# Two widths of rounds in a mixture-of-experts stage, and one-hot rows made by two engines

**Trace summary.** One profiled execution on the slowest core, in us unless ns is written; L12 is line 12 of the kernel. 1 busy time (PEld: TensorE's weight loads), 2 busy tenths in 40 slices (PEclk: granted clock), 3 DMA queues, 4 the chain that ended last, 5 costly groups with the idle time before them and its releaser, 6 DMA issues.

```text
span 622.3 us, 14610 instructions
## 1 busy us (share of the span) xinstructions
PE 588.5 (95%) x3649; PEld 513.3 (82%) x3651; DVE 435.7 (70%) x1017; ACT 360.9 (58%) x603; POOL 386.6 (62%) x435
## 2 busy tenths in 40 slices
PE   2899999999999899899999999999999999999994
PEld 1678788888778787789899898999989889889983
DVE  6878888877698976576766667666675767567541
ACT  5456676757432223466666666766666666576751
POOL 5835777646629787736576566656646666466634
PEclk9999999999799999999999999999999999999998
DMA  7611323256734267789999999989998999989856
GB/s 294 201 35 63 111 81 127 102 204 243 250 95 63 35 152 186 165 270 224 264 250 240 274 215 256 258 218 290 225 284 216 245 276 230 272 223 257 197 75 76
DMA packets 57295, 120.52 MB, mean 194 GB/s; under 512 B 7344, under 2 KB 8496, under 8 KB 56752
## 3 DMA queue, kind: packets, MB, share of 16 engines
q0 software_dynamic: 22720, 55.06, 40.7%
q1 hardware_dynamic: 34544, 65.10, 32.0%
HBM read 88.42 MB, written 36.96 MB: 201 GB/s over the span
## 4 chain that ended last, share of the span: by engine, by line
PE 64%; DVE 4%; DMA 4%; POOL 2%; issue 1%; POOLq 0%; ACT 0%; DVEq 0%; SPq 0%; ACTq 0%
PE sps_gu L212 7%; PE sps_gu L214 7%; PE sps_gu L213 7%; PE sps_t L212 5%; PE sps_t L213 4%; PE sps_t L214 4%; PE sps_y L214 4%; PE sps_y L212 4%; PE sps_y L213 4%; PE sps_cols L1182 3%; PE sps_table L214 3%; PE sps_table L213 3%; PE sps_table L212 3%; PE sps_rank L1182 2%; DVE r_hot L1500 2%
## 5 line engine op out<-in xcount | busy, mean ns | idle before, releaser
L1473 DVE TENSOR_TENSOR wl<-raw,wh 128x1024 fp32r<-128x1024 f32 x96 | 117.2, 1221 | 20.4 <-ACT wh L1308 14.6
L1308 ACT ACTIVATE wh<-raw 128x1024 fp32r<-128x1024 f32 x96 | 101.3, 1055 | 0.0
L1039 POOL DMA_INDIRECT out<-r_oh,scatter x32 | 54.5, 1702 | 47.0 <-ACT spare_tiles L1372 27.2
L212 PE MATMUL sps_gu<-s_xth,wh 128*128 128x256 f32 (+1 forms) x256 | 76.3, 298 | 1.1 <-issue 1.0
L214 PE MATMUL sps_gu<-s_xth,wl 128*128 128x256 f32 (+1 forms) x256 | 75.8, 296 | 0.0
L213 PE MATMUL sps_gu<-s_xtl,wh 128*128 128x256 f32 (+1 forms) x256 | 75.8, 296 | 0.0
L1039 POOL DMA_INDIRECT out<-r_rank,scatter x16 | 25.9, 1619 | 59.9 <-ACT r_oh L1372 40.6
L1016 POOL DMA_INDIRECT spare_tiles<-hb_dram,gather x48 | 49.3, 1026 | 19.7 <-issue 14.3
L212 PEld LDWEIGHTS sps_gu<-s_xth,wh 128*128 128x128 f32 x256 | 48.5, 190 | 4.6 <-issue 3.0
L213 PEld LDWEIGHTS sps_gu<-s_xtl,wh 128*128 128x128 f32 x256 | 48.5, 190 | 1.0
L214 PEld LDWEIGHTS sps_gu<-s_xth,wl 128*128 128x128 f32 x256 | 48.6, 190 | 0.0
(11 more groups left out here) (402 smaller groups left out, 1847.9 us busy)
## 6 DMA issues: line engine op xcount, KB each, us to landing
raw<-in_experts_w SPq DMA_DIRECT2D x192, 256.0 KB
craw<-in_ctx_w SPq DMA_DIRECT2D x4, 1024.0 KB, 7.8
out<-hb_dram SPq DMA_DIRECT2D x4, 1024.0 KB, 13.1
out<-both POOLq DMA_DIRECT2D x13, 256.0 KB, 4.2
both<-hb_dram SPq DMA_DIRECT2D x10, 256.0 KB, 5.3
spare_tiles<-hb_dram SPq DMA_DIRECT2D x6, 256.0 KB, 6.3
spare_tiles<-hb_dram,gather POOLq DMA_INDIRECT x48
sraw<-in_sg SPq DMA_DIRECT2D x1, 512.0 KB
```

Source lines behind the costliest of these rows:

```text
L212: pe.matmul(acc, left_hi, right_hi, start=start, stop=False)
L1039: pool.indirect_dma_start(m.out, bass.IndirectOffsetOnAxis(ap=sidx[0:n, j:j + 1], axis=0), e_y[j][0:n], None, compute_op=ALU.add).then_inc ...
L1308: nc.scalar.activation(m.wh[:, b, ROWS[part]], m.raw[:, b, ROWS[part]], ACT.Copy).then_inc(e_hi[b][part], 1)
L1473: dve.tensor_tensor(m.wl[:, b, ROWS[part]], m.raw[:, b, ROWS[part]], m.wh[:, b, ROWS[part]].bitcast(F32), ALU.subtract).then_inc(e_lo[b][p ...
```

**Old kernel.**

- median of 3 runs: 622.38 us
- profiled execution, its own time: 624.09 us
- its span, first to last instruction: 622.3 us
- PE busy: 588.5 us (95%)
- DVE, ACT, POOL busy: 435.7, 360.9, 386.6 us
- mean granted TensorE clock: 0.991
- HBM: 201 GB/s over the span

**Reference program.**

```
h = rmsnorm(layernorm(x)) * norm_w
scores = softmax(h @ gate_w.T)                  # 2048 tokens x 32 experts
topk_w, topk_ids = top_k(scores, 4); topk_w /= sum(topk_w)
routed[t] = sum over the 4 experts e of t: topk_w * ((silu(g) * u) @ w2[e]),  g, u = split(h[t] @ w13[e])
shared = silu(h @ shared_gate) * (h @ shared_up) @ shared_down
out = x + h' + routed + shared                  # h' is the residual, inner width 256
```

**Change tried.** Three things change.

1. The first eight turns are narrow: small block 240 columns (tiles 128 + 112 rows), large block 272 (128 + 128 + 16 rows). They take the first eight experts with at most 240 tokens and the first eight with 257 to 272. The other turns keep 256 and 320 and take what is left. The loop over the turns becomes: turn 0, loop 1 to 6, turn 7, turn 8, loop 9 to last - 1, last turn.
2. The assignment on DVE in rounds 3 to 6 of pass 2 gets more operations (16 more in round 3, one more in round 4, five more or moved in round 5, one more in round 6), and `TABLED` goes from 8 to 9. The table of turns has 76 entries a row for 64.
3. POOL makes the row one-hots of k = 0 and 1 only. Those of k = 2 and 3 are made by ACT: an activation Abs of (value - column), then Relu of (1 - distance), each 128x128, at the end of each ACT round.

```diff
-MAX_TURNS = E2
+NARROW_SMALL = 2 * P - P // 8
+NARROW_LARGE = 2 * P + P // 8
+NARROW = 8
+MAX_TURNS = E2 + 6
-WIDTH = (SMALL, LARGE)
-ROWS_OF = (P, P, P, P, P // 2)
+WIDTH = ((NARROW_SMALL, NARROW_LARGE), (SMALL, LARGE))
+ROWS_OF = ((P, NARROW_SMALL - P, P, P, NARROW_LARGE - 2 * P), (P, P, P, P, LARGE - 2 * P))
-        TABLED = 8
+        BY_POOL = 2
+        TABLED = 9
...
-                    for k in range(K):
+                    for k in range(BY_POOL):
                         row = nc.gpsimd.tensor_scalar(hot[:, g % 2 * K + k, 0:P], m.iota_row[:], sel[:, 2, g, k:k + 1], None, ALU.is_equal)
...
             def table(g):
                 pe.wait_ge(s["hot_rows"], g + 1)
+                pe.wait_ge(s["hot_rows_act"], g + 1)
...
-                        mm = three_products(pe, e_gu[o][:, 0:WIDTH[b]], m.wh[:, b, c, f], m.wl[:, b, c, f], e_xth[b][:, c], e_xtl[b][:, c],
+                        mm = three_products(pe, e_gu[o][:, 0:n], m.wh[:, b, c, f], m.wl[:, b, c, f], e_xth[b][:, c, 0:n], e_xtl[b][:, c, 0:n],
...
-            step(0, first=True)
-            with pe.Fori(1, turns - 1) as turn:
-                step(turn)
-            step(turns - 1, last=True)
+            step(0, 0, 0, 0, first=True)
+            with pe.Fori(1, NARROW - 1) as turn:
+                step(turn, 0, 0, 0)
+            step(NARROW - 1, 0, 0, 1)
+            step(NARROW, 0, 1, 1)
+            with pe.Fori(NARROW + 1, turns - 1) as turn:
+                step(turn, 1, 1, 1)
+            step(turns - 1, 1, 1, 1, last=True)
...
+            def row_hots(g):
+                act.wait_ge(s["selected"], 1)
+                wait(act, s["table"], (g - 1) * K)
+                for k in range(BY_POOL, K):
+                    nc.scalar.activation(hot[:, g % 2 * K + k, 0:P], m.iota_row[:], ACT.Abs, bias=sel[:, 2, g, k:k + 1], scale=-1.0).then_inc(s["distance"], 1)
+                for k in range(BY_POOL, K):
+                    act.wait_ge(s["distance"], g * (K - BY_POOL) + k - BY_POOL + 1)
+                    row = nc.scalar.activation(hot[:, g % 2 * K + k, 0:P], hot[:, g % 2 * K + k, 0:P].bitcast(F32), ACT.Relu, bias=m.ones[:, 0:1], scale=-1.0)
+                row.then_inc(s["hot_rows_act"], 1)
...
                     nc.scalar.activation(y[y_slot(i - 2)], y_bank(i - 2)[:], ACT.Copy).then_inc(s["y"], 1)
+                for g in hots_of(i):
+                    row_hots(g)
...
                 if i == 3:
                     dve.tensor_scalar(many, row[:, 1, :], float(SMALL + P), None, ALU.is_ge)
+                    dve.tensor_scalar(near_small, row[:, 1, :], float(NARROW_SMALL + P - 1), None, ALU.is_le)
...
+                    dve.tensor_tensor_scan(nth_small, near_small, row[:, 3, :], 0.0, ALU.add, ALU.add)
...
+                    k_(dve.tensor_tensor(length, length, near_small, ALU.subtract))
+                    dve.tensor_tensor(large, large, near_large, ALU.subtract)
...
+                    k_(dve.tensor_tensor(length, length, near_large, ALU.subtract))
```

More of the change, by code:

```diff
@@ L1010, in _, with gather @@
             pool.wait_ge(s["base"], 16 * RING)
-            def gather(j, turn):
+            def gather(j, turn, wide=0):
                 pool.wait_ge(e["gi"], 5 * turn + j + 1)
@@ L1023, in meets, with add @@
                 return last >= first
-            def add(j, turn, unless=None):
+            def add(j, turn, wide=0, unless=None):
                 pool.wait_ge(e["si"], 5 * turn + j + 1)
@@ L1171, in g2, with turned_rows @@
                 mm.then_inc(s["g2"], 1)
-            def turned_rows(j, turn):
+            def turned_rows(j, turn, wide=0):
                 pe.wait_ge(e_gx[j], 16 * (turn + 1))
@@ L1177, in turned_rows @@
                     pe.wait_ge(s["y"], LATE + 1)
-                n = ROWS_OF[j]
+                n = ROWS_OF[wide][j]
                 if n < P:
@@ L1225, in _, with gate_up @@
             turns = number_of_turns(pe, m.tab2)
-            def gate_up(b, turn, between=(), downs=False):
-                k = 2 * turn + b
+            def gate_up(b, turn, wide, between=(), downs=False):
+                k, n = 2 * turn + b, WIDTH[wide][b]
                 first = isinstance(k, int) and k == 0
@@ L1245, in gate_up, with down @@
                         for j in TILES[0]:
-                            down(j, turn)
+                            down(j, turn, wide)
                     if place == 2:
-                        for j, of in between:
-                            turned_rows(j, of)
-            def down(j, turn):
+                        for j, *of in between:
+                            turned_rows(j, *of)
+            def down(j, turn, wide):
                 b = BLOCK[j]
@@ L1403, in step @@
                     weights(0, "rows_b", turn + 1)
-                high_a(1, 0, turn)
-                silu(1, 1, turn)
+                high_a(1, 0, turn, wide)
+                silu(1, 1, turn, wide)
                 if not last:
-                    high_rows(0, turn + 1)
-                    high_rows(1, turn + 1)
+                    high_rows(0, turn + 1, ahead)
+                    high_rows(1, turn + 1, ahead)
                     weights(1, "rows_c", turn)
-                high_a(1, 1, turn)
+                high_a(1, 1, turn, wide)
                 if not last:
                     columns = columns_of(act, m.tab2, 0, turn)
-                    scaled(0, columns[0], turn)
-                    scaled(1, columns[1], turn)
-            step(0, first=True)
-            with act.Fori(1, turns - 1) as turn:
-                step(turn)
-            step(turns - 1, last=True)
+                    scaled(0, columns[0], turn, wide)
+                    scaled(1, columns[1], turn, wide)
+            step(0, 0, 0, 0, first=True)
+            with act.Fori(1, NARROW - 1) as turn:
+                step(turn, 0, 0, 0)
+            step(NARROW - 1, 0, 0, 1)
+            step(NARROW, 0, 1, 1)
+            with act.Fori(NARROW + 1, turns - 1) as turn:
+                step(turn, 1, 1, 1)
+            step(turns - 1, 1, 1, 1, last=True)
             columns = columns_of(act, m.tab2, 1, turns - 1)
             for j, column in zip(TILES[1], columns):
-                scaled(j, column, turns - 1, final_bank(j))
+                scaled(j, column, turns - 1, 1, final_bank(j))
         @block.vector
@@ L1555, in _ @@
             many = blk[:, 7]
+            near_large, near_small = (ranked[:, 3 * MAX2 + 4 * E2 + 8 + r * E2:3 * MAX2 + 4 * E2 + 8 + (r + 1) * E2] for r in range(2))
+            nth_large, nth_small = blk[:, 9], blk[:, 10]
+            narrow, narrow_slot, narrow_large = (ranked[:, 3 * MAX2 + 6 * E2 + 8 + r:3 * MAX2 + 6 * E2 + 9 + r] for r in range(3))
             n_large = ahead[:, E2 - 1:E2]
@@ L1574, in _ @@
                     dve.tensor_tensor_scan(ahead, large, row[:, 3, :], 0.0, ALU.add, ALU.add)
+                    dve.scalar_tensor_tensor(out=slot, in0=narrow, scalar=float(-4 * P), in1=slot, op0=ALU.mult, op1=ALU.add)
                     k_(dve.tensor_tensor_scan(upto, length, row[:, 3, :], 0.0, ALU.add, ALU.add))
```

226 lines of the change are left out of this document (127 added, 99 removed).

**Estimate beforehand.** PE was taken to bound the routed stage, with DVE close behind it in pass 2. 624.09 - 9.8 + 5.0 = 619.3 us for the profiled execution, 1.7 above the median: 617.6 us; 8-in-10 range 611.0 to 623.5.

**Outcome.** Faster: a run takes 1.1% less time than it did.

The changed kernel takes 613.65 us (median of four runs, 613.43 to 617.37) where the kernel before takes 621.15 beside it: ratio 0.9892, 95% interval 0.9852 to 0.9932. Run again on another chip (the last experiment) it gives 614.55 against 620.17, ratio 0.9910 (0.9895 to 0.9925). It is faster by about one per cent. Every ratio here is formed from the executions of a comparison as a whole and need not equal the quotient of the two medians. The profiled execution has a time of 617.37 us and a span of 615.6; the kernel before had 624.09 and 622.3.

What follows compares the result with a forecast made beforehand.

Steps and rivals of the forecast that it cites:

- rival 1: Pass 2 loses nothing: DVE regains its lag, ACT's one-hots cost nothing, POOL's wait goes; 611.7 us, chance 0.20.
- Narrow turns, -9.8: Routed stage: cheaper 240- and 272-column matmuls, less 0.1 for the partial tile, save 1.2 us in each of eight turns.
- Rival 2: Routed stage: 240-column matmuls save nothing, paced by their weight loads, with pass 2 as forecast; 620.2 us, chance 0.16.
- Rival 4: Routed stage: fp32r matmuls under 256 columns are a different, slower kind of work; +43 us, so 660, chance 0.03.
- The rest of the turn at 0: Routed stage: transfers, ACT's weight conversions and POOL's work have room in the shorter turns; costed at 0.
- Pass 2, +5.0: PE's ledger over rounds 5 to 14, with DVE's longer assignment and ACT's program order, sums to +4.8, taken as +5.0.
- mechanism of the odd rounds: Pass 2: ACT's one-hots wait for table matmuls, delaying silu, the high half and DVE; PE stands 0.9 to 1.0 us.
- ACT's order: Pass 2: silu queued behind waiting one-hots costs PE +1.0 us in round 5 and +0.9 each in rounds 11 and 13.
- POOL's relief: Pass 2, round 14: POOL has two fewer one-hots for the last tile, so PE's wait for it goes; -0.9 us.
- Rival 3: Pass 2: ACT's program order stalls PE in every round, not only the odd ones; 629.6 us, chance 0.06.
- Rival 5: ACT: Abs or Relu needs an activation table switch before silu in 16 places; +16 us, so 634, chance 0.03.
- TABLED = 9: Pass 2: round 8 loses the 1.56 us stand and turn-table matmuls (-2.6 us); round 9 gets +1.0 for those matmuls.

Runs made afterwards that it cites:

- 160-column run: Changed kernel with gate_up of the small block in narrow turns multiplying only 160 of its 240 columns, products of the other 80 left out; 616.94 us, one execution.
- POOL all: Changed kernel with all four row one-hots of a tile back on POOL; 612.38 us against 619.85, ratio 0.9880.
- ACT later: Changed kernel with ACT's row one-hots written after the high half of t2 in the next round; 609.01 us against 619.85, ratio 0.9837.

**Why the prediction was right.**

I forecast 617.6 us, 0.992 of 622.38; it is 613.65, and 0.9892 by the ratio, inside the range of 611.0 to 623.5. The time alone doesn't speak for my forecast: it lies just under the 614 to 621 that I gave it and just over the 609.5 to 613.5 of rival 1. The marks decide, since pass 2 lost 5.07 us, which rival 1 excludes. For the profiled executions I forecast a gain of 4.8 us and it is 6.7, 1.9 more. The narrow turns gave 1.3 of that more than I had put down, and the turns of the kernel before had in its profiled execution an excess of 1.1 that no narrow turn explains; against this the changed kernel's pass 2 began 0.4 later. Point by point:

- *What bounds.* PE, in both stages. Right: every narrow turn is full of PE work, and wide turns bring the old time back.
- *Number of turns.* 16, eight narrow. Right: the grouped matmuls show 64 per line at each of the four widths.
- *Narrow turns, -9.8.* Measured -11.1 (wide turns against narrow ones, mark to mark) and -11.3 by the times. The prices of the matmuls were right to a nanosecond: 0.112 for 240 columns as forecast, 0.125 for 272 where I had 0.126, 1.35 us a turn. The mis-sized term is the partial tiles, for which I took 0.1 us a turn away. Instead the transposes of 112 rows are 0.04 cheaper than those of 128, and those of 16 rows 0.03 cheaper than those of 64, and the turn gains 1.42.
- *Rival 2, nothing from 240 columns.* It fell as a time, and the floor it rests on exists, at 0.111 us; 240 columns are about where it begins. The Trainium skill, "TensorE: Matmul & The Clock Gate", section "LDWEIGHTS (loading the stationary operand)", puts a load at columns / 1.2 ns, 107 ns for 128; the 160-column run shows matmuls at 111.5 ns with such loads, 4 ns above it. That the loads are what sets it is argued from this agreement and the difference of the recorded loads; no run here changed the load alone.
- *Rival 4, another kind of work below 256 columns.* Fell.
- *The rest of the turn at 0.* Right in the profiled execution, not in all. Late gathers cost 1.5 to 2.5 us in the early turns of some. I had looked at weights and at POOL's busy time; what POOL's queue waits for was the thing to look at.
- *Pass 2, +5.0.* Measured +5.07. By rounds: forecast +1.0, +1.5, +0.9, -2.6, +3.1, +0.9 in rounds 5, 6, 7, 8, 9, 11 and 0 in 13 and 14 together; measured +1.2, +1.2, +0.5, -2.6, +2.3, +1.25 and +0.10, and +1.17 in round 4, which I had not counted. The mechanism of the odd rounds held, with both of its sizes a little off: DVE began its work behind the mark of round 10 (228.44) 2.9 us late where I had 2.5, and its eight one-hots took 3.55 where I had 3.78. The sum came out right by luck: the round 4 that I had missed is paid by rounds 6, 7 and 9, which I had too dear.
- *What is whose.* Worse than the sum. I put 2.8 us down to ACT's order and 0.9 to POOL's relief. Moving only the order gave 5.7, since rounds 4, 6 and 7 carry it as well, and the relief is worth 3.1 (from POOL all to ACT later). The two errors cancelled. For the relief I had counted only the end of PE's wait for POOL; that DVE's one-hots get shorter beside a POOL with half the rows was no term of my sum.
- *Rival 1, pass 2 loses nothing.* Fell for this kernel; it is what the kernel with ACT's one-hots later does (66.80 us for 67.41).
- *Rival 3* fell as a time, and even rounds 10 and 12 are as before. Even round 4 did stand, by the wait for the selection shown above, and not by the wait for a table that the rival names. *Rival 5* fell. ACT has three table loads in the whole program, none at a line of the one-hots, and their two steps take 0.39 us each (groups of the changed kernel by shape, as in the earlier trace rows):

```profile
L1350 ACT ACTIVATE r_hot<-iota_row,r_sel 128x128 fp32r<-128x128 f32 x32 | 11.1, 394 | 24.6 <-PE sps_table L1201 21.6 <-DVEq L1581 3.1
...
L1353 ACT ACTIVATE r_hot<-r_hot,ones 128x128 fp32r<-128x128 f32 x32 | 10.9, 388 | 0.0
...
L567 ACT ACT_TABLE_LOAD x1 | 1.3, 1283 | 0.7 <-PEq L1772 0.7
L610 ACT ACT_TABLE_LOAD x1 | 1.3, 1283 | 0.0
L1356 ACT ACT_TABLE_LOAD x1 | 1.3, 1283 | 0.0
```

  That is what the Trainium skill, "ScalarE: Activation LUTs", section "Table sets: the hidden batching unit", says of relu and abs; the trace agrees.
- *TABLED = 9.* The forecast counted it as a shift of the stand. In the profiled executions it is worth 2.5 us, 1.7 of it the clock that fell behind the longer stand; by the medians it is 1.0, not told apart from nothing.

Open: why the gather is late in some executions and not in others, and how often the clock falls behind a stand of 1.85 us. No run changed POOL's order in the first turns.

**What to carry to other kernels.**

When work is moved to an engine that is half idle, ask first where in its program it stands: a wait that is harmless for the new work holds up everything that is written behind it, and here the same instructions, against leaving them on POOL, cost 2.6 us of pass 2 in one place and gained 3.1 in another. Narrower operands pay in proportion to columns on a full PE, down to a floor; read the floor from a run at a far smaller size before cutting further. When a gain and a loss lie in two stages, measure each between marks inside its stage, since the total hides both, and a right total does not mean that the parts were right.

**What the runs showed of the hardware.**

- fp32r matmuls with a 128-column weight load each start at best every 0.111 us: 0.1121 at 240 columns, 0.1115 at 160, 0.119 at 256, 0.125 at 272.
- In one execution a stand of PE of 1.85 us was followed by a stretch at 1.2 GHz, granted clock 0.62 from 218 to 222 us, with matmuls of 512 columns 0.43 us apart. A stand of 1.56 us at the same place in the kernel before was not followed by one; the clock was 1.00 there. A stand can so cost nearly twice its length.
- DVE's 128x288 one-hots, the same instruction, come eight in 3.8 to 4.2 us in the kernel before and eight in 3.5 to 3.6 where POOL has half as many row one-hots beside them. Only the third part of the change on the old kernel gives this already, 527 ns each for 562. With POOL all, 4.19 us went with a POOL busy throughout and 3.52 with one busy for half of it.
- With the same code up to there, the granted clock in the 10 us from 160 was 0.66, 0.83 or 1.00 in different executions, which moves everything behind by up to some 4 us.
